# The self-attention loop of a decoder kernel: the order of VectorE's maxima and of TensorE's value products

## The chip, the cores and the metric

The kernel runs on 1 core of one Trainium2 chip. The metric is the device time of one execution in microseconds (us): the median of 3 runs is 796.58 us, the runs lie between 791.53 and 797.67. The profile is of one further execution.

## The reference, cut to what matters

Six sublayers on `x` of shape (2, 256, 512), each added to its input and normalised. The first three are a masked product, a product with the quantised context, and a clustered dense layer. The fourth is the one that the change touches, causal self-attention with 32 heads of 16 and a linear bias by distance:

```python
qkv = hidden_states @ w_attn + b_attn
scores = jnp.einsum('bqhd,bkhd->bhqk', q, k) * SCALE
scores = jnp.where(causal[None, None], scores + bias[None], -jnp.inf)
attn = jax.nn.softmax(scores, axis=-1)
out = jnp.einsum('bhqk,bkhd->bqhd', attn, v).reshape(B, S, HIDDEN)
return out @ w_proj + b_proj
```

The fifth is cross attention to a context of (2, 512, 512), with 8 key and value heads of 128, whose keys are normalised (a root mean square over each head). The sixth adds a product with a base weight and a weighted sum over 8 experts.

## The kernel before, in words

Each engine has its own list of instructions, written out by hand, and the lists meet at semaphores. The order within a list is fixed; an instruction that waits holds up all behind it on its engine.

The self-attention is one loop of eight rounds, i = 0 to 7 (the first and the last written out, the six between in a loop of two rounds per turn). A round treats four heads, as eight units u = 0 to 7. A unit is one head of one batch row: `e = u // 4` is the head pair, `hd = u // 2 % 2` the head in it, `b = u % 2` the batch row. A unit's scores take 128 x 384 numbers: 128 queries by 128 keys, and 128 queries by 256 keys.

In the same loop TensorE computes keys and values of the cross attention: each round one tile of the context (128 rows), by four context halves, n = 0, 1 for keys and n = 2, 3 for values. A half has four chunks, and a chunk is three matmuls (`product`, L1674: the weights and inputs are split into a high and a low part, and low by high, high by low, high by high are summed). A slot, as this text calls it, is what TensorE does from the scores of one unit to those of the next: `scores(u)` (L1859, L1860), two chunks of context (L1876 to L1879), the six matmuls of `probs_values` (L1844), and in slots 0, 1, 4, 5, 6 and 7 four transpositions (`transpose_stack` L1827, `transpose_keys` L1887).

The way of a unit:

1. TensorE: `scores(u)` into bank 1 or 2. It waits until the maxima of unit u - 2 are done (L1858).
2. VectorE: `maxima(u)` (L1373): bias added, negated, stored in `rowp[u % 2]`, with the row maximum. Two instructions.
3. ScalarE: `exponentials(u)` (L832), in place in `rowp`, with the row sums.
4. VectorE: `two_parts(u)` (L1339, L1341): the scaled exponentials as a high and a low 16-bit part, into `phl[u % 2]`. It waits for ScalarE and for the DMA of unit u - 2, which read that buffer (L1337).
5. SP: `transpose_probs` (L398 to L405): a transposing DMA from `phl[u % 2]` to `ptb[u % 2]`. It waits for `two_parts(u)`, and for the value products of unit u - 2, which read that buffer (L402). In each round SP also loads the next context tile, between the DMAs of unit 7 and unit 0 (L411), and in the last round two weights (L414, L417).
6. TensorE: `probs_values(u)` (L1830), two slots behind the scores, into bank 5, which holds the four units of a head pair. The first unit of a pair waits until the row sum of the pair before has read the bank (L1837).
7. VectorE: `rows_sum` (L1347) and `rows_out` (L1354 to L1359) once per head pair: the sum of the three parts of the values, the reciprocal, the output `ao`.

The keys of the context go: halves 0 and 1 on TensorE, square on ScalarE (L841), `key_sum` on VectorE (L1380, L1383), power on POOL (L544), `key_rows` on VectorE (L1391), which frees banks 6 and 7 for halves 2 and 3 (the wait is L1873) and gives what `transpose_keys` reads. ScalarE's copies of the transposed stacks (L810, L813, L814), the square and the exponentials follow each other in one list.

VectorE's list for slot u is in `dve_body` (L1396 to L1413): parts of u - 1, then maxima of u; key sums at u = 2 and 4, key rows at u = 3 and 5; the row sum ahead of the parts at u = 2 (for the pair of the round before) and 6, the row output behind the maxima of the same u.

Behind the last round come the transposition of `ao` (L1937), its split by ScalarE (L901) and VectorE (L1426), and the projection (L1949).

## Time and profile before

| | us |
|---|---|
| median of 3 runs | 796.58 |
| the profiled execution | 800.47 |
| its span, first to last instruction | 798.3 |
| PE busy | 726.6 (91%) |
| DVE busy | 618.6 (77%) |
| ACT busy | 460.8 (58%) |
| POOL busy | 330.8 (41%) |
| self-attention loop, within the span | about 115 to 300 |

The share of busy time is a mean over stages with different limits. PE is TensorE's matmuls and PEld its weight loads, DVE is VectorE, ACT ScalarE, POOL GpSimd, SP the engine that issues the DMAs here (SPq its queue). L12 is line 12 of the kernel. Matmuls are pipelined and their ends are modelled, so that neighbouring ones overlap in the rows: the time of one is best read from start to start. Brackets at the end of a row of a timeline give the idle time of the engine before it and what ended it. TensorE's clock is granted in two levels, 2.4 GHz (1.00) and 1.2 GHz (0.50), and a window's number is the mean.

### The profile page before, as it was taken

Reading aid. Unit: us, or ns where it says so; the run is one execution under the profiler, and the core shown is the slowest. Engines: PE = TensorE matmul, PEld = TensorE weight load, DVE = VectorE, ACT = ScalarE, POOL = GpSimd, SP = SyncE. Lnnn points to the kernel's source line nnn. Section 1 sums busy time; section 2 is a strip of 40 time slices with the busy share of each in tenths; the row PEclk is TensorE's granted clock in tenths of the full one; section 3 lists DMA queues with packets and bytes.
Section 4 is the critical chain, followed back from the end, with each engine's and each line's share of the span. In section 5 each row is a group of like instructions: output and inputs, shape, how many; then the busy total and the mean of one; then the engine's idle time right before and its main releaser. Section 6 shows DMA issues by size and latency. Waiting matters only on the chain.

```text
span 798.3 us, 14142 instructions
## 1 busy us (share of the span) xinstructions
PE 726.6 (91%) x4191; PEld 587.6 (74%) x4191; DVE 618.6 (77%) x1611; ACT 460.8 (58%) x1059; POOL 330.8 (41%) x321
## 2 busy tenths in 40 slices
PE   5798988798899768979999999999999999999895
PEld 2365866666666647768888888888888888888784
DVE  3867768778888764788978878879789788798876
ACT  2842336666766642476666666576566665766610
POOL 0144985545555434334422434244234323412323
PEclk9969997989999967999999999999999999999998
DMA  9720304434434652011101110110011101030101
GB/s 319 250 107 1 131 7 74 84 73 85 90 82 83 130 113 80 0 53 53 54 5 50 53 53 0 53 53 36 17 53 53 50 3 53 0 105 0 42 2 53
DMA packets 73043, 51.92 MB, mean 65 GB/s; under 512 B 52977, under 2 KB 57585, under 8 KB 73009
## 3 DMA queue, kind: packets, MB, share of 16 engines
q1 hardware_dynamic: 73008, 51.50, 23.1%
q8 instruction: 17, 0.28, 0.1%
q14 instruction: 18, 0.14, 0.1%
HBM read 37.86 MB, written 1.05 MB: 49 GB/s over the span
## 4 chain that ended last, share of the span: by engine, by line
PE 58%; DVE 15%; ACT 8%; DMA 8%; issue 7%; POOL 4%; DVEq 0%; SPq 0%; ACTq 0%; POOLq 0%
PE bank L1676 14%; PE bank L1678 14%; PE bank L1677 14%; DMA ptb<-phl 7%; PE bank L2012 7%; PE bank L1699 3%; DVE ptl L1501 2%; DVE phl L1341 2%; DVE phl L1339 1%; ACT wqh L820 1%; DVE px L1486 1%; ACT rowp L832 1%; PE bank L1827 1%; POOL wkl L497 1%; ACT px L953 1%
## 5 line engine op out<-in xcount | busy, mean ns | idle before, releaser
L953 ACT ACTIVATE px<-px,small 128x512 f32<-128x512 f32 x128 | 91.5, 717 | 122.7 <-DVE small L1486 122.7
L606 POOL TENSOR_TENSOR wol<-stg,woh 128x512 fp32r<-128x512 f32 x32 | 40.4, 1298 | 113.5 <-ACT woh L913 113.5
L1501 DVE TENSOR_TENSOR ptl<-bank,pth 128x512 fp32r<-128x512 f32 x128 | 82.1, 683 | 5.6 <-ACT pth L959 4.5
L621 POOL TENSOR_TENSOR small<-small,half 128x4 f32<-128x4 f32 x32 | 36.1, 1128 | 116.3 <-DVE small L1464 116.3
L1486 DVE CUSTOM_DVE_ANT_0 px<-bank,mk 128x512 f32<-128x512 f32 x128 | 82.8, 682 | 1.6 <-PE bank L1678 1.6
L1676 PE MATMUL bank<-ptl,vh 128*128 128x256 f32 x256 | 74.8, 292 | 6.4 <-DVE ptl L1501 3.7
L832 ACT ACTIVATE rowp<-rowp,nrm 128x128 f32<-128x128 f32 (+1 forms) x128 | 57.1, 447 | 39.6 <-DVE nrm L1373 38.9
L1677 PE MATMUL bank<-pth,vl 128*128 128x256 f32 x256 | 72.2, 282 | 0.0
L1678 PE MATMUL bank<-pth,vh 128*128 128x256 f32 x256 | 72.2, 282 | 0.0
L2012 PE MATMUL bank<-cst,px 128*128 128x128 f32 x512 | 69.7, 276 | 1.6 <-DVE px L1495 1.6
L959 ACT ACTIVATE pth<-bank 128x512 fp32r<-128x512 f32 x128 | 69.3, 596 | 1.1 <-PE bank L2012 0.2
L1495 DVE TENSOR_SCALAR px<-px,small 128x512 f32<-128x512 f32 x128 | 62.5, 488 | 4.5
L2012 PEld LDWEIGHTS bank<-cst,px 128*128 128x128 f32 x512 | 56.7, 141 | 6.5 <-DVE px L1495 3.7
L1506 DVE TENSOR_TENSOR otl<-bank,oth 128x256 fp32r<-128x256 f32 x64 | 27.0, 421 | 38.7 <-ACT oth L964 38.3
L1676 PE MATMUL bank<-kl,qth 128*128 128x512 f32 x128 | 55.7, 435 | 0.7 <-DVE qtl L1476 0.7
L1676 PEld LDWEIGHTS bank<-ptl,vh 128*128 128x128 f32 x256 | 48.6, 190 | 9.7 <-issue 8.4
L1676 PE MATMUL bank<-wql,xth 128*128 128x512 f32 x128 | 51.1, 399 | 0.7 <-ACT yb L931 0.7
L1676 PE MATMUL bank<-wol,oth 128*128 128x512 f32 x128 | 50.4, 394 | 1.0 <-issue 1.0
L1677 PE MATMUL bank<-wqh,xtl 128*128 128x512 f32 x128 | 50.5, 395 | 0.0
L1678 PE MATMUL bank<-kh,qth 128*128 128x512 f32 x128 | 50.4, 394 | 0.0
L1678 PE MATMUL bank<-wqh,xth 128*128 128x512 f32 x128 | 50.4, 394 | 0.0
L1844 PEld LDWEIGHTS bank<-v,ptb 128*128 128x128 f16 x384 | 15.4, 100 | 47.0 <-issue 29.1
(249 smaller groups left out, 2151.5 us busy)
## 6 DMA issues: line engine op xcount, KB each, us to landing
stg<-in_wqT SPq DMA_DIRECT2D x8, 1024.0 KB, 5.6
stg<-in_woT SPq DMA_DIRECT2D x8, 1024.0 KB, 5.3
waraw<-in_waT SPq DMA_DIRECT2D x1, 3072.0 KB, 15.7
ctxn<-in_ctx SPq DMA_DIRECT2D x2, 1024.0 KB, 13.7
ctr<-in_ctxT SPq DMA_DIRECT2D x8, 256.0 KB, 2.9
wkraw<-in_wkT SPq DMA_DIRECT2D x1, 2048.0 KB, 7.8
wvraw<-in_wvT SPq DMA_DIRECT2D x1, 2048.0 KB, 7.9
m<-in_m0T SPq DMA_DIRECT2D x2, 512.0 KB, 3.8
```

The lines of the kernel that those rows point to most:

```text
L606: pool.tensor_tensor(wol[:, j, :], stg[:, j, :], woh[:, j, :].bitcast(F32), ALU.subtract)\
L621: pool.tensor_tensor(qpw[:, 4 * slot:4 * slot + 4], qss[:, 4 * slot:4 * slot + 4], half[:, 0:4], ALU.pow)\
L832: act.activation(r, r, ACT.Exp, scale=-1.0, bias=nrm[:, 2 * (u % 2) + q:2 * (u % 2) + q + 1], accum_out=zsum[:, z:z + 1]).then_inc(ex_done, 1)
L953: act.activation(px[k][:], px[k][:], ACT.Exp, scale=-1.0, bias=xmx[:, k:k + 1], accum_out=xz[:, k:k + 1]).then_inc(s_exp, 1)
L959: act.activation(pth[:, :, q * P:(q + 1) * P], bank[2 + q][:].rearrange("p (k q) -> p k q", q=P), ACT.Copy).then_inc(p_high, 1)
L1486: dve.tensor_tensor_reduce(px[k][:], of[:], mk[:, q, :], -1.0, 3e38, ALU.add, ALU.min, xmx[:, k:k + 1]).then_inc(s_max, 1)
L1495: dve.tensor_scalar(px[k][:], px[k][:], xzi[:, k:k + 1], None, ALU.mult).then_inc(p_norm, 1)
L1501: dve.tensor_tensor(ptl[:, :, cols], bank[2 + q][:].rearrange("p (k q) -> p k q", q=P), pth[:, :, cols].bitcast(F32), ALU.subtract).then_i ...
L1676: pe.matmul(into, lh, rl, start=first, stop=False)
L1677: pe.matmul(into, ll, rh, start=False, stop=False)
L1678: return pe.matmul(into, lh, rh, start=False, stop=last)
L2012: ins = pe.transpose(bank[2 + q][:, n * P:(n + 1) * P], px[k][:, n * P:(n + 1) * P], ident)
```

## The change

On VectorE, `maxima(u)` comes ahead of `two_parts(u - 1)` and waits for `two_parts(u - 2)` by a semaphore. The row sum and the row output stand together, one slot later than before (u = 7 and u = 3), behind the key rows. On TensorE, `probs_values` runs three slots behind the scores, not two. The two head pairs write into banks 5 and 4 in turn, and the first unit of a pair waits for the row sum of the pair two before. In the last round, behind slot 7, the remaining products are ordered anew around the last context half. ScalarE, POOL and SP keep their lists.

```diff
--- before.py
+++ after.py
@@ -351,6 +351,7 @@
         QKV_ORDER = (2, 0, 1)
         PAIRS_OF_TILES = ((0, 1), (2, 3))
         SPARE = 5
+        PV_BANK = (5, 4)
         PROJ_BANK = (2, 3, 4, 7)
         AO_BANK = (1, 0, 1, 0)
         NEXT_BANK = (SPARE, 7)
@@ -1345,7 +1346,7 @@
 
                 dve.wait_ge(pv_done, i * 8 + 4 * e + 4)
                 dve.tensor_reduce(orow[:].rearrange("p (a d) -> p a d", d=D1),
-                                  bank[5][:, 0:2 * T * 3 * D1].rearrange("p (a k d) -> p a d k", k=3, d=D1),
+                                  bank[PV_BANK[e]][:, 0:2 * T * 3 * D1].rearrange("p (a k d) -> p a d k", k=3, d=D1),
                                   AX_X, ALU.add).then_inc(pv_out, 1)
 
             def rows_out(i, e):
@@ -1367,6 +1368,8 @@
                     dve.wait_ge(sc_done, i * 8 + u + 1)
                     if u % 2 == 0:
                         dve.wait_ge(bias_ready, i * 4 + u // 2 + 1)
+                    if not (first and u < 2):
+                        dve.wait_ge(phl_ready, i * 8 + (u - 1))
                     dve.sem_inc(dve_passed, 1)
                     for q in range(2):
                         cols = slice(0, P) if q == 0 else slice(P, KQ)
@@ -1394,23 +1397,21 @@
                         .then_inc(k_row, 1)
 
                 for u in range(8):
-                    if u == 6:
-                        rows_sum(i, 0)
-                    if u == 2 and not first:
-                        rows_sum(i - 1, 1)
+                    maxima(u)
                     if u:
                         two_parts(i, u - 1)
                     elif not first:
                         two_parts(i - 1, 7)
-                    maxima(u)
                     if u in (2, 4):
                         key_sum(u // 2 - 1)
-                    if u == 6:
-                        rows_out(i, 0)
-                    if u == 2 and not first:
-                        rows_out(i - 1, 1)
                     if u in (3, 5):
                         key_rows(u // 2 - 1)
+                    if u == 7:
+                        rows_sum(i, 0)
+                        rows_out(i, 0)
+                    if u == 3 and not first:
+                        rows_sum(i - 1, 1)
+                        rows_out(i - 1, 1)
 
             dve_body(0, first=True)
             with dve.Fori(0, CT // 2 - 1) as j:
@@ -1833,15 +1834,15 @@
                 if u % 4 == 0:
                     if isinstance(i, int) and i * 8 + u == 0:
                         pe.wait_ge(v_low, T)
-                    else:
-                        pe.wait_ge(pv_out, i * 2 + e)
+                    elif not (isinstance(i, int) and i == 0):
+                        pe.wait_ge(pv_out, i * 2 + e - 1)
                 for q in range(2):
                     a = (2 * b + q) * 2 + hd
                     blocks = [(0, 0)] if q == 0 else [(1, 0), (2, 1)]
                     steps = [(part, k, kt_) for k, kt_ in blocks for part in range(2)]
                     for n, (part, k, kt_) in enumerate(steps):
                         at_v = (2 * b + kt_) * H1 * 3 * D1 + (2 * e + hd) * 3 * D1
-                        ins = pe.matmul(bank[5][:, a * 3 * D1:(a + 1) * 3 * D1],
+                        ins = pe.matmul(bank[PV_BANK[e]][:, a * 3 * D1:(a + 1) * 3 * D1],
                                         ptb[:, u % 2, (3 * part + k) * P:(3 * part + k + 1) * P],
                                         v3[:, bass.ds(i * (4 * 3 * D1) + at_v, 3 * D1)],
                                         start=n == 0, stop=n == len(steps) - 1)
@@ -1901,10 +1902,10 @@
                         context_half(u // 2, (2, 3) if u % 2 else (0, 1))
                     elif u == 0:
                         context_half(1, (2, 3))
-                    if u >= 2:
-                        probs_values(i, u - 2)
+                    if u >= 3:
+                        probs_values(i, u - 3)
                     elif not first:
-                        probs_values(i - 1, u + 6)
+                        probs_values(i - 1, u + 5)
                     if u < 2:
                         transpose_stack(i * 2 + 1, i * 6 + 2 + u, u)
                     if u == 4:
@@ -1915,10 +1916,11 @@
                         transpose_keys(1)
                 if last:
                     context_half(3, (0, 1))
+                    probs_values(i, 5)
+                    transpose_keys(1)
+                    context_half(3, (2, 3))
                     probs_values(i, 6)
                     probs_values(i, 7)
-                    transpose_keys(1)
-                    context_half(3, (2, 3))
 
             pe_body(0, 0, first=True)
             with pe.Fori(0, CT // 2 - 1) as j:
```

## Rows read from the trace of the kernel before

**Rows 1.** The page: its chain that ended last, by line (share of the span)
```profile
PE bank L1676 14%; PE bank L1678 14%; PE bank L1677 14%; DMA ptb<-phl 7%; PE bank L2012 7%; PE bank L1699 3%; DVE ptl L1501 2%; DVE phl L1341 2%; DVE phl L1339 1%; ACT wqh L820 1%; DVE px L1486 1%; ACT rowp L832 1%; PE bank L1827 1%; POOL wkl L497 1%; ACT px L953 1%
```

**Rows 2.** The chain of waits in order of time: start us, us, what
```profile
153.10 5.11 DMA ptb<-phl
```

**Rows 3.** The instructions on tile ptb: the transposing DMA, ns min/median/max, and its landing
```profile
L404 SPq DMA_TRANSPOSE ptb<-phl x64: 1210/1212/2374, 117.9 to 296.2; - x64
...
DMA to landing us min/median/max: 2.7/2.7/6.2
```

**Rows 4.** TensorE's timeline: start us, us, engine, line, operation, tiles, count, [idle before <- releaser]
```profile
185.38 0.30 PE L1859 MATMUL bank<-kza,qt 128*128 128x128 f32 x1
...
187.70 0.34 PE L1844 MATMUL bank<-v,ptb 128*128 x6 [0.46 <-DMA ptb<-phl]
...
188.44 0.30 PE L1859 MATMUL bank<-kzb,qt 128*128 128x128 f32 x1
...
194.53 0.50 PE L1676 MATMUL bank<-wvl,cth 128*128 128x512 f32 x1 [0.99 <-DVE yb L1391]
...
199.77 0.40 PE L1676 MATMUL bank<-wvl,cth 128*128 128x512 f32 x1
...
201.78 0.31 PE L1859 MATMUL bank<-kzb,qt 128*128 128x128 f32 x1
...
204.18 0.31 PE L1859 MATMUL bank<-kza,qt 128*128 128x128 f32 x1
...
206.94 0.31 PE L1859 MATMUL bank<-kza,qt 128*128 128x128 f32 x1
```

**Rows 5.** VectorE's timeline in the same round, columns the same
```profile
190.57 0.69 DVE L1380 TENSOR_REDUCE nrm<-yb 128x4 f32<-128x512 f32 x1 [0.34 <-ACT yb L841]
...
191.37 0.17 DVE L1354 TENSOR_SCALAR nrm<-nrm 128x8 f32<-128x8 f32 x1
...
193.79 0.68 DVE L1391 TENSOR_TENSOR yb<-bank,nrm 128x512 f32<-128x512 f32 x1
...
198.48 0.69 DVE L1391 TENSOR_TENSOR yb<-bank,nrm 128x512 f32<-128x512 f32 x1
...
199.09 0.56 DVE L1347 TENSOR_REDUCE orow<-bank 128x128 f32<-128x384 f32 x1
...
199.56 0.35 DVE L1339 TENSOR_SCALAR phl<-rowp 128x384 f16<-128x384 f32 x1
...
200.97 0.17 DVE L1354 TENSOR_SCALAR nrm<-nrm 128x8 f32<-128x8 f32 x1
...
201.87 0.36 DVE L1339 TENSOR_SCALAR phl<-rowp 128x384 f16<-128x384 f32 x1
...
205.14 1.07 DVE L1341 SCALAR_TENSOR_TENSOR phl<-rowp,phl 128x384 f16<-128x384 f32 x1
```

**Rows 6.** VectorE's timeline, the second key rows (L1391) of rounds 1, 2 and 6
```profile
150.93 0.69 DVE L1391 TENSOR_TENSOR yb<-bank,nrm 128x512 f32<-128x512 f32 x1
...
175.54 0.69 DVE L1391 TENSOR_TENSOR yb<-bank,nrm 128x512 f32<-128x512 f32 x1
...
263.13 0.69 DVE L1391 TENSOR_TENSOR yb<-bank,nrm 128x512 f32<-128x512 f32 x1
```

**Rows 7.** The DMA queue's timeline: four transposing issues in a row
```profile
193.48 8.40 SPq L404 DMA_TRANSPOSE ptb<-phl  x4
```

**Rows 8.** Timelines of TensorE, VectorE and ScalarE behind the last round
```profile
298.98 0.42 PE L1844 MATMUL bank<-v,ptb 128*128 128x48 bf16 x6 [1.09 <-DMA ptb<-phl]
...
299.44 0.56 DVE L1347 TENSOR_REDUCE orow<-bank 128x128 f32<-128x384 f32 x1 [3.40 <-PE bank L1844]
...
304.68 1.08 ACT L901 ACTIVATE ath<-bank 128x512 fp32r<-128x512 f32 x2
...
306.15 0.77 PE L1676 MATMUL bank<-wpl,ath 128*128 128x512 f32 x1 [2.08 <-DVE atl L1426]
```

**Rows 9.** Windows: us, busy (instructions) of PE, PEld, DVE, ACT, POOL; clock, DMA share, GB/s
```profile
160.00:165.00 5.00, 5.00 (x34) 3.77 (x33) 2.30 (x11) 3.37 (x11) 0.66 (x1) 0.79 0.53 120
```

## The prediction

> **What bounds the kernel now.** I read the page's chain first: three products of the split weights carry 42% and the transposing DMA (L404) 7% [rows 1]. Those 7% lie in one stage, the self-attention loop, from 115 to 300 us. The chain in order of time shows there a returning pattern: DMA, value products, a transposition, ScalarE's copies, VectorE, DMA again. Then TensorE's timeline of one round (i = 3). I call slot u what TensorE does between scores(u) and scores(u+1): scores, two context chunks, six value products, and in six of eight slots a transposition of four. From 185.38 to 206.94 the round takes 21.56 us [rows 4]. Slot 7 (201.78 to 204.18) has no wait and takes 2.40. Slot 0 takes 2.76 and slot 1 takes 3.06; 187.70 shows why: the value products wait for their DMA. At 194.53 the chunk of slot 4 waits 0.99 for the key rows of VectorE (L1391). Chunk 6 starts at 199.77, right behind its scores and without a wait. So two things end last: the DMA of unit 7 in slots 0 and 1, and VectorE's key rows in slot 4.
>
> The chain between them: the transposition of slot 1 ends at 188.44, ScalarE copies and squares, VectorE sums at 190.57, the key rows start at 193.79, the second key rows at 198.48, and chunk 6 comes at 199.77 [rows 4, 5]. VectorE's durations, start to start: parts and maxima of a unit 1.41 (199.56 to 200.97), of which the maxima are 0.55 and the parts 0.86; key sum 0.80 (190.57 to 191.37); key rows 0.61 (198.48 to 199.09); row sum 0.47 (199.09 to 199.56); row output 0.90 (200.97 to 201.87) [rows 5].
>
> **The change, part by part.**
>
> *Value products one slot later.* The cover of the DMA grows by one slot. The landing takes 2.7 us and the issue 1.21 [rows 3]. Slots 0 and 1 lose their waits: (2.76 - 2.40) + (3.06 - 2.40) = 1.02 us per round [rows 4]. TensorE issues the same instructions; nothing is added. The DMA of unit u still waits for the products of u-2, since the transposed tile has two buffers. Both moved by a slot, so from that release to the products of u there are two slots as before, over 4.1 us against 0.16 + 2.7. This is covered while slots are above 1.5 us. The parts of u+2 wait for that landing too: from the release about 3.0, while in the new order they come two slots plus scores (0.4) and maxima (0.55) later, 5 to 5.7. Covered, except in slot 3, where the DMA of unit 0 queues behind the context load on SP; I put 0.2 there.
>
> *Two banks.* The products of a new head pair no longer wait for the row sum of the pair before, but for the one before that. No wait of this kind stands in the round shown, so its worth is zero; it is what lets the row sum move back by a slot.
>
> *Maxima first.* The maxima of u+1 no longer stand behind the parts of u, which wait for ScalarE. But the parts now stand behind maxima that wait for the scores. Costed alone it moves each DMA later by up to 0.55, which the new slot hides. The added wait of the maxima on the parts two units back finds them done; it can cost the overlap of two neighbours, from nothing to 0.15 us at the three of eight units where nothing stands between. VectorE has idle time in slots 0, 1, 2 and 7, so I take zero; TensorE would be who waits.
>
> *Row sum and output moved behind key rows.* Here the change takes and gives. Key rows of slot 3, counted from the end of slot 1: sum at 2.13 (190.57 - 188.44), then 0.80, maxima 0.55, parts 0.86, and 0.61 for the rows, together 4.95. I add 0.2 for the DMA of unit 0 and 0.25 for slowed parts, bounded below by nothing and above by about 0.5, what L1341 takes too long at its worst (1.07 at 205.14, against 0.86 - 0.35 = 0.51 start to start) [rows 5]. That gives 5.4; now it is 193.79 + 0.68 - 188.44 = 6.0. From there to the end of the second key rows now takes 199.09 - 194.40 = 4.7. The change puts row sum and output, 0.47 + 0.90, between them, and takes out 0.1 in which VectorE waited: 5.95. So the second rows end at 11.35 after slot 1. TensorE reaches chunk 6 earlier than that: two slots of 2.40 behind chunk 4, at 10.3. So a **new wait of about 1.1 us appears in slot 6**, and chunk 6 starts at 11.4, against 11.33 now (199.77 - 188.44). From there to the end of the next slot 1: 2.01 (to 201.78), then 2.40 for each of slots 7, 0 and 1: 9.21. The round is 20.6 instead of 21.56, 0.95 less: of all that is loosened only the waits of slots 0 and 1 are won. Six passages between rounds give 5.7, the one into the last round 0.6.
>
> *Late landings.* Round 1 to 2 takes 175.54 - 150.93 = 24.6, round 2 to 3 takes 22.9, and the three after them (263.13 - 198.48) / 3 = 21.55 [rows 5, 6]. Excess 3.1 and 1.4. The first has a DMA of 5.11 us [rows 2], 2.4 too long, and behind it a clock of 0.79 of full [rows 9]. A slot of 2.40 more cover takes that up, but the parts two units on wait for the landing too. Of 4.5 I take 2.5; ends 0 and 4.5. If the clock, which falls to its 1.2 GHz level for a part of that window, stays up, another 0.5 of this comes. The Trainium skill, "TensorE: Matmul & The Clock Gate", section "HAM oscillation", says that products waiting at each tile for a transfer lose the full clock time and again. By that rule the whole 4.5 would come back and the sum be 2.0 larger.
>
> *Last round.* Its slots 4 to 7 hold one chunk each and it is set by landings that share the queue with two weight loads (the longest 6.2 us [rows 3]). The moved row output costs VectorE 1.37 there, the earlier products win about that: zero, between -1.5 and +2. But behind it the order changes: context half 3 is now ahead of the products of units 6 and 7. Now 7.17 us pass between the last products and the projection (298.98 to 306.15) [rows 8], since key transposition, six matmuls at the low clock, and three copies of ScalarE come after. In the new order only this follows: 0.46 to the row sum, 1.37 for sum and output, 0.8 for a transposition at the low clock (0.41 in slot 1 at the full one), 0.2 of handing over, and 1.47 from ScalarE's copy to the projection (304.68 to 306.15). That is 4.3, and 2.9 are won. Lower end zero, if ScalarE is late.
>
> **Sum.** 5.7 + 0.6 + 2.5 + 2.9 = 11.7, say 12 us. The profiled execution took 800.5 us and would take 788.5. It stands 3.9 above the median of 796.58, so the median goes to 784.6.
>
> **Rivals.**
>
> *A, slower.* VectorE becomes the bound and the new slot 6 wait grows. Place: from the key rows to the second key rows. It decides when this stretch passes 6.9 us instead of 5.95; then the round is longer than now. For it: maxima that wait for scores hold up parts, and slowed parts (0.5 each) may fall three or four times into it, where I have next to none. Price at 8.3 us: 1.4 more than now in seven rounds, 9.8; if the late landings give nothing and the end gives nothing, 806. Against: VectorE shows gaps elsewhere in the round. Chance 0.13.
>
> *B, more gained.* The key rows come sooner than I worked out and TensorE sets the pace: six slots of 2.40 and two of 2.05 (a slot less the 0.41 of its transposition, rounded) are 18.5, with 0.9 of waits left 19.4. Seven rounds win 2.1 instead of 0.9: 8 more, 777. For it: the wait of 0.99 in slot 4 could go. Against: row output stands in the way. Chance 0.17.
>
> *C, no difference.* The transposing DMAs follow one another, and a unit cannot be faster than a landing: 2.7 by 8 is 21.6, just the round of now. Then only the end is won: 793.7. Against it stand four issues in 8.40 us, (8.40 - 1.21) / 3 = 2.40 apart, with landings of 2.7 [rows 3, 7]. They overlap. The Trainium skill, "DMA: Bandwidth & Descriptors", section "Anatomy of one DMA", gives about 2.0 us of each transfer to set-up and completion. It would leave 0.7 us in which the transfers exclude one another, and the trace agrees as far as 2.40 goes. To this case I also count a gain lost again in later stages. Chance 0.20.
>
> **How the numbers follow.** The forecast has 0.50, with its own range of 779 to 791. A change below 1% (8.0 us) cannot be told from none here: 788.6 and 804.6 are the limits. Faster: 0.43 of the forecast and 0.17 of B, 0.60. Same: 0.07 and 0.20 of C, 0.27. Slower: 0.13. The range 776 to 795 holds the forecast, C, and most of B; it leaves out A and B's lower tail.
>
> **What would show it.** Value products without a DMA wait in slots 0 and 1; a round of 20.6; a wait on L1391 of about 1 us in slot 4 and a new one of about 1.1 in slot 6; 4.3 us from the last products to the projection. If slot 6 shows no wait, the stretch of 5.95 was wrong and B holds. If parts wait for landings in every slot, C. If chunk 6 waits over 2 us, A.

## The result

The changed kernel takes 802.18 us (median of 4 runs, 801.88 to 802.59), the kernel before 795.92 in the same comparison (791.53 to 797.67). The ratio is 1.0087 with a 95% interval of [1.0046, 1.0129]: slower, by 6.3 us, where 12 us less were forecast. One warning for all that follows: what lies outside the loop took 599.0 to 605.8 us in the profiled executions, with no pattern by kernel. So times are compared by medians, and stretches of the loop by their own rows. From the first scores to the first matmul of the projection (L1677 with `wpl`) the loop takes 193.2 us before and 199.4 after, in one profiled execution each. These 6.2 us are as much as the medians differ by; the spans of the two executions differ by 1.8 only, for the rest took 605.1 before and 600.7 after. Of the 6.2, 1.5 are in round 0 (22.47 to 23.98), 5.4 in rounds 1 to 6 (mean 22.24 to 23.14), and the last round with its end gives 0.7 back.

After the change lines stand one to three numbers further down: parts L1340 and L1342, row sum L1348, row output L1355 to L1360, maxima L1376, key rows L1394. The page of the changed kernel, busy times and the chain:

```profile
PE 717.4 (90%) x4191; PEld 583.9 (73%) x4191; DVE 632.5 (79%) x1611; ACT 459.9 (57%) x1059; POOL 329.9 (41%) x321
...
PE 54%; DVE 21%; issue 8%; ACT 5%; POOL 5%; DMA 5%; SPq 1%; DVEq 1%; POOLq 0%; ACTq 0%
PE bank L1677 15%; PE bank L1679 14%; PE bank L1678 14%; PE bank L2014 6%; DMA ptb<-phl 3%; DVE phl L1342 3%; DVE ptl L1502 2%; DVE phl L1340 2%; DVE rowp L1376 2%; DMA ctxn<-in_ctx 2%; DVE px L1487 1%; ACT wqh L821 1%; POOL wkl L498 1%; DVE yb L1394 1%; ACT px L954 1%
```

The transposing DMA, 7% of the chain in [rows 1], is down to 3%. The parts rose from 2% and 1% to 3% and 2%, and the maxima (L1376) and the key rows (L1394) have come in. TensorE's timeline of the changed kernel for the round of [rows 4]: the first scores behind slots 1, 6, 7, 0 and 1, and every wait:

```profile
184.30 0.30 PE L1860 MATMUL bank<-kzb,qt 128*128 128x128 f32 x1
186.50 0.34 PE L1845 MATMUL bank<-v,ptb 128*128 x6 [0.36 <-DMA ptb<-phl]
...
189.43 0.35 PE L1845 MATMUL bank<-v,ptb 128*128 x6 [0.83 <-DMA ptb<-phl]
...
191.00 0.50 PE L1677 MATMUL bank<-wvl,cth 128*128 128x512 f32 x1 [0.75 <-DVE yb L1394]
...
198.29 0.50 PE L1677 MATMUL bank<-wvl,cth 128*128 128x512 f32 x1 [2.42 <-DVE yb L1394]
...
200.35 0.30 PE L1860 MATMUL bank<-kzb,qt 128*128 128x128 f32 x1
202.62 0.31 PE L1860 MATMUL bank<-kza,qt 128*128 128x128 f32 x1
204.87 0.30 PE L1860 MATMUL bank<-kza,qt 128*128 128x128 f32 x1
207.13 0.30 PE L1860 MATMUL bank<-kzb,qt 128*128 128x128 f32 x1
```

Slots 7, 0 and 1 take 2.27, 2.25 and 2.26 with no wait, as forecast (2.40 each). The time is lost in slot 6: 2.42 us for the second key rows, where nothing was waited for before. From 184.30 to 207.13 the round takes 22.83 us. VectorE's timeline, and GpSimd's where it lies beside, show why:

```profile
190.27 0.68 DVE L1394 TENSOR_TENSOR yb<-bank,nrm 128x512 f32<-128x512 f32 x1
190.87 0.54 DVE L1348 TENSOR_REDUCE orow<-bank 128x128 f32<-128x384 f32 x1
191.34 0.41 DVE L1355 TENSOR_SCALAR nrm<-nrm 128x8 f32<-128x8 f32 x1
191.68 1.29 POOL L482 TENSOR_TENSOR ctl<-ctr,cth 128x512 fp32r<-128x512 f32 x1
191.79 0.20 DVE L1357 RECIPROCAL nrm<-nrm 128x8 f32<-128x8 f32 x1
192.15 0.97 DVE L1360 TENSOR_TENSOR ao<-orow,nrm 128x128 f32 x1 [0.17 <-DVE nrm L1357]
193.05 0.28 DVE L1376 CUSTOM_DVE_ANT_0 rowp<-bank,bias 128x128 f32<-128x128 f32 x1
...
194.46 0.68 DVE L1383 TENSOR_REDUCE nrm<-yb 128x4 f32<-128x512 f32 x1
...
195.56 0.29 DVE L1376 CUSTOM_DVE_ANT_0 rowp<-bank,bias 128x128 f32<-128x128 f32 x1 [0.22 <-issue]
...
196.12 0.35 DVE L1340 TENSOR_SCALAR phl<-rowp 128x384 f16<-128x384 f32 x1
196.40 0.83 POOL L552 TENSOR_TENSOR bias<-cst 128x384 f32<-128x384 f32 x1
196.51 1.13 DVE L1342 SCALAR_TENSOR_TENSOR phl<-rowp,phl 128x384 f16<-128x384 f32 x1
197.56 0.68 DVE L1394 TENSOR_TENSOR yb<-bank,nrm 128x512 f32<-128x512 f32 x1
...
201.05 0.29 DVE L1376 CUSTOM_DVE_ANT_0 rowp<-bank,bias 128x128 f32<-128x128 f32 x1 [1.39 <-PE bank L1861]
```

Key rows to second key rows is 7.29 us (190.27 to 197.56). The row output takes 1.71 (191.34 to 193.05) where [rows 5] had 0.90, since its last line, 0.29 elsewhere, ends only just behind GpSimd's context split (192.97). The parts take 1.44 (196.12 to 197.56) where 0.86 is their undisturbed length, since L1342 ends only behind GpSimd's bias at 197.23. The key sum and its gap take 1.10 (194.46 to 195.56) where it was 0.80.

What VectorE waits for, by line, over five rounds (142.86 to 255.22 before, 140.77 to 256.75 after; busy, mean ns, idle before and its releasers). First the kernel before, then the changed one:

```profile
L1341 DVE SCALAR_TENSOR_TENSOR phl<-rowp,phl 128x384 f16<-128x384 f32 x40 | 27.0, 676 | 1.4
L1373 DVE CUSTOM_DVE_ANT_0 rowp<-bank,bias 128x128 f32<-128x128 f32 x80 | 25.1, 349 | 2.1 <-PE bank L1860 2.0
L1339 DVE TENSOR_SCALAR phl<-rowp 128x384 f16<-128x384 f32 x40 | 16.7, 416 | 11.0 <-ACT rowp L832 8.1 <-DMA ptb<-phl 2.3
...
L1359 DVE TENSOR_TENSOR ao<-orow,nrm 128x128 f32 x10 | 2.9, 293 | 2.5 <-DVE nrm L1356 2.5
```

```profile
L1342 DVE SCALAR_TENSOR_TENSOR phl<-rowp,phl 128x384 f16<-128x384 f32 x41 | 30.0, 732 | 1.4
L1376 DVE CUSTOM_DVE_ANT_0 rowp<-bank,bias 128x128 f32<-128x128 f32 x80 | 25.3, 353 | 13.8 <-PE bank L1861 9.6 <-issue 1.8 <-DVE phl L1342 1.6
L1340 DVE TENSOR_SCALAR phl<-rowp 128x384 f16<-128x384 f32 x40 | 17.0, 424 | 0.1
L1360 DVE TENSOR_TENSOR ao<-orow,nrm 128x128 f32 x10 | 7.0, 701 | 2.0 <-DVE nrm L1357 2.0
```

The parts' 8.1 us of waiting for ScalarE are gone; the maxima now wait 13.8, of which 9.6 for scores, for the most part those that TensorE issues behind slot 6's wait. The parts stand behind them. So the round has become a loop through VectorE's list: from the maxima at 177.99 to those at 201.05 VectorE waits for another engine, where the profile names one, only once for more than 0.1 us. That is the last 1.39 us, for scores that stood behind slot 6's wait for VectorE.

### The profile page after: what moved, and what is told of

It is laid out like the page before. It is cut to its first block, busy times and chain, and to the rows that moved or that the text cites. A ratio compares the mean times of both kernels' runs of the same rounds, so it can differ in the third digit from the quotient of the medians.

```text
span 800.1 us, 14157 instructions
## 1 busy us (share of the span) xinstructions
PE 717.4 (90%) x4191; PEld 583.9 (73%) x4191; DVE 632.5 (79%) x1611; ACT 459.9 (57%) x1059; POOL 329.9 (41%) x321
## 3 DMA queue, kind: packets, MB, share of 16 engines
q1 hardware_dynamic: 73008, 51.50, 22.9%
HBM read 37.86 MB, written 1.05 MB: 49 GB/s over the span
## 4 chain that ended last, share of the span: by engine, by line
PE 54%; DVE 21%; issue 8%; ACT 5%; POOL 5%; DMA 5%; SPq 1%; DVEq 1%; POOLq 0%; ACTq 0%
PE bank L1677 15%; PE bank L1679 14%; PE bank L1678 14%; PE bank L2014 6%; DMA ptb<-phl 3%; DVE phl L1342 3%; DVE ptl L1502 2%; DVE phl L1340 2%; DVE rowp L1376 2%; DMA ctxn<-in_ctx 2%; DVE px L1487 1%; ACT wqh L821 1%; POOL wkl L498 1%; DVE yb L1394 1%; ACT px L954 1%
## 5 line engine op out<-in xcount | busy, mean ns | idle before, releaser
L954 ACT ACTIVATE px<-px,small 128x512 f32<-128x512 f32 x128 | 91.5, 716 | 121.7 <-DVE small L1487 121.7
L1677 PE MATMUL bank<-ptl,vh 128*128 128x256 f32 x256 | 74.8, 292 | 5.6 <-DVE ptl L1502 3.7
L1376 DVE CUSTOM_DVE_ANT_0 rowp<-bank,bias 128x128 f32<-128x128 f32 (+1 forms) x128 | 40.5, 353 | 21.4 <-PE bank L1861 15.5
L1677 PE MATMUL bank<-kl,qth 128*128 128x512 f32 x128 | 56.1, 439 | 0.6 <-DVE qtl L1477 0.6
L1677 PEld LDWEIGHTS bank<-ptl,vh 128*128 128x128 f32 x256 | 48.6, 190 | 8.7 <-issue 7.4
L1677 PE MATMUL bank<-wql,xth 128*128 128x512 f32 x128 | 51.0, 399 | 0.7 <-ACT yb L932 0.7
L1677 PE MATMUL bank<-wol,oth 128*128 128x512 f32 x128 | 50.3, 393 | 1.0 <-issue 1.0
```

Source lines behind the costliest of these rows:

```text
L954: act.activation(px[k][:], px[k][:], ACT.Exp, scale=-1.0, bias=xmx[:, k:k + 1], accum_out=xz[:, k:k + 1]).then_inc(s_exp, 1)
L1376: dve.tensor_tensor_reduce(rowp[:, u % 2, cols], bank[1 + u % 2][:, cols], bias[:, u // 2 % 2, cols], -1.0, 3e38, ALU.add, ALU.min, nrm[:, ...
L1677: pe.matmul(into, lh, rl, start=first, stop=False)
```

## The experiments

Two theories. **V**: VectorE's list up to the second key rows holds slot 6, and what was put into it (row output, waiting maxima, stretches beside GpSimd) is the loss. **D**: the transposing transfers and the third slot are the loss. The table gathers what was measured; a ratio is against the kernel before on the same chip; the runs were spread over several chips, so two changed versions are best compared by their ratios. The last three columns come from one profiled execution each: the mean of rounds 1 to 6, from key rows to second key rows (mean of the same rounds), and VectorE's busy time in them. How far one execution can be off shows in four pairs of versions whose rounds 1 to 6 are the same program: 22.24 and 22.09 (before, with the tail), 23.14 and 23.53 (changed, with the split moved), 21.51 and 22.11, 21.61 and 21.21. A difference of up to 0.6 us a round, 3.6 over six, says nothing by itself; VectorE's busy time differs by 1.2 at most in these pairs.

| kernel | time us | ratio [95%] | round | stretch | VectorE |
|---|---|---|---|---|---|
| before | 793.6 to 795.9 | 1 | 22.24 | 4.78 | 107.5 |
| changed | 802.18 | 1.0087 [1.0046, 1.0129] | 23.14 | 7.32 | 117.9 |
| before, maxima first | 826.18 | 1.0384 [1.0322, 1.0445] | 26.61 | 6.71 | 115.1 |
| changed, old VectorE order | 797.49 | 1.0025 [0.9996, 1.0055] | 22.76 | 6.95 | 115.5 |
| changed, light bias | 797.07 | 1.0028 [0.9999, 1.0058] | 22.68 | 6.77 | 109.2 |
| before, light bias | 791.09 | 0.9943 [0.9910, 0.9976] | 21.07 | 4.57 | 103.7 |
| before, tail alone | 797.99 | 1.0015 [0.9985, 1.0044] | 22.09 | 4.81 | 106.3 |
| changed, context load later | 806.76 | 1.0138 [1.0100, 1.0176] | 23.93 | 7.77 | 119.6 |
| changed, output moved | 797.78 | 1.0023 [0.9993, 1.0052] | 22.23 | 6.64 | 119.1 |
| old order, output moved | 794.94 | 0.9994 [0.9971, 1.0017] | 22.28 | 5.48 | 110.2 |
| output moved, key rows between | 803.19 | 1.0116 [1.0066, 1.0166] | 23.57 | 7.14 | 121.7 |
| the same, old order | 806.62 | 1.0151 [1.0101, 1.0201] | 24.14 | 7.04 | 118.3 |
| changed, split after output | 800.51 | 1.0085 [1.0049, 1.0120] | 23.53 | 7.33 | 118.9 |
| before, ScalarE's bias | 794.86 | 1.0001 [0.9966, 1.0036] | 21.51 | 4.72 | 103.5 |
| changed, ScalarE's bias | 797.08 | 1.0034 [1.0002, 1.0067] | 22.36 | 6.67 | 108.1 |
| old order, output moved, ScalarE's bias | 794.70 | 0.9995 [0.9970, 1.0021] | 22.72 | 5.54 | 105.0 |
| before, tail, ScalarE's bias | 793.90 | 0.9982 [0.9956, 1.0008] | 22.11 | 4.79 | 104.5 |
| changed, output moved, ScalarE's bias | 791.49 | 0.9942 [0.9913, 0.9971] | 21.61 | 5.62 | 108.2 |
| the same, split after output | 789.05 | 0.9916 [0.9884, 0.9948] | 21.21 | 5.62 | 107.8 |

**1. The two halves of the change.** Maxima first alone, with its wait, on the kernel before (products two slots behind, one bank):

```diff
                 for u in range(8):
+                    maxima(u)      # with the wait on phl_ready, i * 8 + (u - 1)
...
                     elif not first:
                         two_parts(i - 1, 7)
-                    maxima(u)
```

> The kernel before with one part of the change: maxima(u) ahead of two_parts(u - 1), with the new wait on the parts two units back; value products two slots behind and one bank as before. Before is 795.9 us, after 802.2. Theory V (VectorE's list is full between the transposition of slot 1 and the second key rows, and waits and slowed parts on it set the round): each DMA starts up to 0.55 us later with no third slot to cover it, and the waits cost about 0.2 us a unit, so 0.5 to 1.5 us a round more than before: 800 to 808 us. Rival D (the loss comes from the third slot and its two-buffer ring of DMAs, and the order on VectorE is harmless): 793 to 797 us.

It took 826.18 us, 31 more than before, beyond both expectations. Its TensorE and VectorE timelines, in order:

```profile
187.70 0.35 PE L1846 MATMUL bank<-v,ptb 128*128 x6 [2.23 <-DMA ptb<-phl]
188.55 0.46 PE L1861 MATMUL bank<-kzb,qt 128*128 128x128 f32 x1
...
189.56 0.29 DVE L1375 CUSTOM_DVE_ANT_0 rowp<-bank,bias 128x128 f32<-128x128 f32 x1 [2.72 <-PE bank L1862]
...
193.14 0.29 DVE L1375 CUSTOM_DVE_ANT_0 rowp<-bank,bias 128x128 f32<-128x128 f32 x1 [1.85 <-PE bank L1862]
```

That is a closed circle: the parts of u stand behind the maxima of u + 1, these wait for the scores, the scores stand on TensorE behind the products of u - 2, and these wait for a DMA that in turn waits for parts. From 142 to 255 us, some four rounds of 26.6, the products wait 19.8 us for DMAs and the maxima 28.1 for scores; over the same stretch of the kernel before the products wait 7.0 and the maxima 2.0. With the third slot, and what came with it, the same order costs 5 us and not 31.

The other half, with VectorE's old order of parts and maxima and no new wait:

```diff
-                    maxima(u)
                     if u:
                         two_parts(i, u - 1)
                     elif not first:
                         two_parts(i - 1, 7)
+                    maxima(u)
```

> The changed kernel with VectorE's old order, two_parts(u - 1) and then maxima(u), and without the new wait; value products three slots behind, two banks, row sum and output behind the key rows, and the new end of the last round as in the change. Theory V: the waits of 0.2 us a unit go and the parts no longer stand behind maxima that wait for the scores, but row sum and output are still between the two key rows: 794 to 800 us, below the changed kernel by at least 2 us. Rival D: the third slot is what costs, so 801 to 804 us as the changed kernel.

797.49, as V said: the maxima first, with their new wait, cost 4.7 us of the 6.3, and the runs of the two kernels do not overlap (796.4 to 799.8 against 801.9 to 802.6). The edit takes away order and wait together; neither was run alone. Three slots, two banks, moved row output and tail together gain nothing; the third slot was never run without the others. The waits of the products on DMAs are gone (7.0 us over five rounds before, none here); the value slots wait 13.1 us for the key rows instead of 4.8.

**2. Is it GpSimd beside VectorE?** From the third head on the bias is computed in 8 of its 384 columns, so the output differs and only the time counts. In the changed kernel and in the kernel before:

```diff
-                pool.tensor_tensor(bias[:, slot, :], cst[:, K_REL:K_REL + KQ], ...
+                pool.tensor_tensor(bias[:, slot, 0:w], cst[:, K_REL:K_REL + w], ...   # w = 8
```

> The changed kernel with GpSimd's bias of a head (0.83 us, four a round) cut to 8 of 384 columns from the third head on, so the bias of later heads is wrong; semaphores and order are the same. Theory V with slowed parts as its main term (the sum of VectorE's slowed time in the stretch is some 2 to 3 us a round, of it the bias about half): 1 to 1.5 us a round, 791 to 796 us. If VectorE is bound by its list and its waits and not by slowing: 799 to 802 us. Rival D: no change, 801 to 803 us.

> The kernel before with the same cut of GpSimd's bias. It is the yardstick for the run on the changed kernel. Its chain passes through two slowed parts a round (0.5 us each, one of them beside the bias): theory V expects 0.5 us a round, 791 to 795 us, so less than the cut gives the changed kernel. If it gains as much as the changed kernel does, slowed parts are not what tells the two apart.

5.1 and 3.9 us less (0.6% each). The changed kernel's 797.07 lies in none of its three ranges, between the first two; the other met its range. The two kernels gain nearly the same, so the bias as such does not tell them apart; the stretch between the key rows stays at 6.8 in the changed kernel. That points at the row output in it, and does not yet show it.

**3. Four moves on the changed kernel and the one before.** The tail alone, on the kernel before:

```diff
                     probs_values(i, 6)
-                    probs_values(i, 7)
                     transpose_keys(1)
                     context_half(3, (2, 3))
+                    probs_values(i, 7)
```

> The kernel before with the changed order of the last round's end alone: unit 7's products behind the last two value slots and the second key transposition, nothing else. The prediction's term for the tail (2.9 us) says 791.5 to 793 against 795 for before. If the end is held by VectorE's row output beside GpSimd's split, as the changed kernel's trace shows (6.07 us where 4.3 was forecast, 7.17 before), it gives 1 us or less: 793.5 to 795.5.

797.99 is outside both expectations, and the median shows nothing: its runs lie from 793 to 800, those before from 790 to 802. Its trace has 5.09 us from the last products to the projection, against 7.17 in [rows 8], so the order works; but it cannot be told apart in the time.

SyncE's load of the context tile two units later (`u == 2` for `u == 0`), against the wait of slot 3:

> The changed kernel with SyncE's load of the context tile put two units later in its queue (unit 2 instead of unit 0), so that it no longer stands ahead of the transpositions that slots 2 and 3 wait for (0.36 and 0.83 us a round). Theory V (VectorE's list between the two key rows ends the round, slot 6 waits for it): the time won in slots 2 and 3 is waited for again in slot 6, 801 to 803. Rival D (transposing transfers and their ring set the round of the third slot too): 6 rounds by 0.8 to 1.2 us come back, 795 to 798.

806.76, outside both. The products' DMA waits fell from 2.7 to 1.2 us over five rounds, as wanted, but the wait on the key rows rose from 16.2 to 20.2. ScalarE waits 8.8 us for the tile, and GpSimd's split follows later (195.03 instead of 191.68), nearer to the second key rows. Nothing won in slot 3 is kept: V in this, with a surcharge neither theory named.

The row sum and output of the preceding round's second pair moved behind the second key rows, with only the short scaling left at `u == 3`, on the changed kernel and on the one with the old order. In both, ScalarE's exponentials now wait for the scaling and no longer for the whole output, which loosens one wait more:

```diff
                     if u == 3 and not first:
-                        rows_sum(i - 1, 1)
-                        rows_out(i - 1, 1)
+                        rows_scale(i - 1, 1)
+                    if u == 5 and not first:
+                        rows_sum(i - 1, 1)
+                        rows_out(i - 1, 1, False)
```

> The changed kernel with the row sum and the row output of the preceding round's second pair (0.90 and 1.71 us in its trace) moved out from between the two key rows, behind the second of them; only the 0.1 us scaling of the sums stays, for ScalarE waits on it. Everything else as in the changed kernel. Theory V: second key rows come 2.6 us earlier, slot 6's 2.4 us wait goes, part of it comes back as a wait of the next scores on VectorE: 1 to 1.7 us a round over 6 to 7 rounds, 791 to 796. Rival D: the transfers or the list as a whole hold it, 799 to 803.

> The same move of the row sum and output, on the version with the products three units behind but VectorE's old order (parts ahead of the maxima, 797.5 us). Theory V: slot 6's 0.8 us and part of slot 4's 1.8 us go, 0.5 to 1 us a round, 790 to 794, the fastest of all. Rival D: 796 to 799.

4.4 and 2.6 us less. V has the direction in both, but 797.78 and 794.94 lie between the ranges of V and D, and the old order did not become faster than the kernel before. In the new place the last line of the output takes 0.29 us. VectorE's busy time does not fall, though (119.1 against 117.9): what was won is filled otherwise, as VectorE's and GpSimd's timelines of the first of these kernels show:

```profile
193.25 1.41 POOL L482 TENSOR_TENSOR ctl<-ctr,cth 128x512 fp32r<-128x512 f32 x1
193.54 1.53 DVE L1342 SCALAR_TENSOR_TENSOR phl<-rowp,phl 128x384 f16<-128x384 f32 x1
```

Now the parts run into the context split and take 1.53 instead of 0.56.

**4. Key rows ahead of the parts.** In units 3 and 5 the order becomes maxima, key rows, parts, on both kernels with the output moved:

```diff
                     maxima(u)
+                    if u in (3, 5):
+                        key_rows(u // 2 - 1)
                     if u:
                         two_parts(i, u - 1)
...
-                    if u in (3, 5):
-                        key_rows(u // 2 - 1)
```

> The changed kernel with the row output moved as before (797.8 us), and now the key rows put between the maxima and the parts of units 3 and 5, instead of behind the parts. Nothing is added or taken away. Theory V (the value slots wait for VectorE's key rows, 0.83 and 1.48 us a round in that version's trace, and the parts can wait since the products run three behind): both waits go, 1.5 to 2.3 us a round over 7 rounds, 782 to 788, until VectorE's list as a whole (19.8 us a round) is the bound. Rival D, transfers: the parts of units 2 and 4 come 0.7 us later, the products wait for their transposition instead, 795 to 800.

> The same on the version with VectorE's old order (794.9 us): units 3 and 5 run maxima, key rows, parts, all other units parts, maxima. Theory V: 780 to 787. Rival D: 793 to 798.

Both theories failed, and the time rose: 803.19 and 806.62, 5.4 and 11.7 more than without the edit. Both key rows moved by the same step, so the stretch between them still holds the same list, now 7.1 us long: the parts of unit 2 came to lie beside three instructions of GpSimd, and the key rows now wait for its power, 5.1 us in ten waits. The first key rows came earlier, but it is the second that slot 6 waits for (1.17 us in this round), and the products wait again for their DMAs (8.4 us from 142 to 257 us against 4.7 in the version without the edit). Why this adds up to more than a microsecond a round is only partly accounted for by these waits.

**5. GpSimd's work elsewhere.** The loop's biases made by ScalarE, in all columns, behind every second unit's exponentials (608 ns each there, 827 on GpSimd):

```diff
-                head_bias(i * 4 + 2, 0)       # and the three others, on GpSimd
...
+                    if u % 2 and not (last and u > 3):
+                        act.activation(bias[:, u // 2 % 2, :], cst[:, K_REL:K_REL + KQ], ACT.Copy,
+                                       scale=cst[:, bass.ds(m + K_SLOPE, 1)]).then_inc(bias_ready, 1)
```

On the kernel before, on the changed one, on the changed one with the output moved, and on the old order with the output moved; the fifth has neither third slot nor maxima first, but the tail:

> The kernel before with the head biases of the loop (four a round, 0.83 us each on GpSimd) made by ScalarE behind every second unit's exponentials, in the same columns and with the same result. If GpSimd's reads and writes slow VectorE's elementwise lines, as light biases did (3.9 us less), and ScalarE's 4 x 0.4 to 0.6 us a round fit its idle time: 790 to 793. Rival, ScalarE's exponentials stand on the chain and come later: 796 to 802.

> The changed kernel with the loop's biases made by ScalarE, and nothing else. If the two parts of the loss add (row output's place 4.4 us, contention the rest of 10.7): 795 to 797. If the row output between the key rows is the bound and contention only counts through it: 797 to 800, the stretch from first to second key rows stays near 7 us where the version with both edits shows 5.0 to 5.4.

> The changed kernel with the row output behind the second key rows (797.8 us) and the loop's biases made by ScalarE. Contention as the cause: VectorE's busy time over six rounds falls from 119 to 108 or less, 786 to 791. Chain as the cause: 794 to 798.

> Products three units behind, VectorE's old order, row output behind the second key rows (794.9 us) and the loop's biases made by ScalarE. If GpSimd beside it was what used up the third slot's gain: VectorE's busy time over six rounds falls from 110 to about 104 us, rounds to 21 us or less, 784 to 789. If the chain from the scores to the key rows sets the round whatever it costs: the wait of the value slots on the key rows stays near 12 us over five rounds, 791 to 795 like the kernel before with ScalarE's bias.

> The kernel before with ScalarE's bias and the new order of the last round's end: neither the third slot nor the maxima first. Both did little alone in the medians (794.9 and 798.0 against 794.7) though their traces show the loop 4.8 and 2.6 us shorter. If those are real: 787 to 791. If not: 793 to 797.

The kernel before gains nothing by ScalarE's bias (794.86, between the two expected ranges), where the light bias gave 0.6%. VectorE is relieved alike (103.5 and 103.7 us busy), but the parts wait 13.0 us for exponentials from 133 to 269 us, 10.3 with the light bias: so the bias in ScalarE's list seems to cost what its absence from GpSimd's gives. The version with the tail took 793.90: the shorter loops in the two traces were spread of single executions, as its "if not" had said.

Only one is faster: the changed order, output moved, ScalarE's bias, 791.49 us, ratio 0.9942 [0.9913, 0.9971], 10.7 under the changed kernel and half a microsecond above the range for contention as the cause. Its VectorE timeline:

```profile
184.71 0.68 DVE L1400 TENSOR_TENSOR yb<-bank,nrm 128x512 f32<-128x512 f32 x1
185.31 0.63 DVE L1356 TENSOR_SCALAR nrm<-nrm 128x8 f32<-128x8 f32 x1
...
186.79 0.56 DVE L1344 SCALAR_TENSOR_TENSOR phl<-rowp,phl 128x384 f16<-128x384 f32 x1
187.27 0.68 DVE L1389 TENSOR_REDUCE nrm<-yb 128x4 f32<-128x512 f32 x1
...
189.21 0.56 DVE L1344 SCALAR_TENSOR_TENSOR phl<-rowp,phl 128x384 f16<-128x384 f32 x1
189.68 0.68 DVE L1400 TENSOR_TENSOR yb<-bank,nrm 128x512 f32<-128x512 f32 x1
```

Key rows to second key rows is 4.97 in this round, with both second parts at their bare 0.56 (only the scaling, 0.63, is still long); over the six rounds it is 4.97 to 6.92, 5.62 in the mean. ScalarE's bias alone on the changed kernel leaves 6.67 and 797.08, on the border of its two ranges. From the changed kernel the output's move gives 4.4 us, ScalarE's bias 5.1 and both 10.7: the two are about equally large and add, and only with both is the new order faster than the kernel before. With the old order both edits give 794.70, on the same chip. What the maxima first are worth thus depends on the rest: 4.7 us lost in the changed kernel, 2.8 lost with the output moved, 3.2 won with both edits (791.49 against 794.70; their intervals still overlap by a hair, so this gain is likely and not shown). With the old order VectorE's busy time fell too, from 110 to 105, but the value slots' wait on the key rows stayed at 11.8 us, as the chain theory had said. That one step, parts waiting for exponentials ahead of the next maxima, is what the third slot cannot hide (16.0 us of `DVE phl L1342 <- ACT rowp` in its waits from 140 to 260 us, 8.1 in the kernel before); this is read from the waits and not shown by an edit.

**6. GpSimd's split behind the last output**, on the changed kernel and on the fastest:

```diff
             pool.wait_ge(kv_done, 4 * CT)
+            pool.wait_ge(o_out, 2 * CT)
             wq_low(0)
```

> The changed kernel with GpSimd's split of the query weights behind the last row output instead of behind the last context product. If GpSimd beside it is what makes the last sum's scaling and the row output 1.23 and 1.00 us long, these two go to 0.2 and 0.3 to 0.5 us and from the last products to the projection 6.07 us become 4.3 to 4.9; in the time 1 to 1.7 us, 800 to 802. Rival: these lengths come from somewhere else, 6 us stay and 802.

> The changed kernel with the row output behind the second key rows, the biases made by ScalarE (791.5 us) and GpSimd's split of the query weights behind the last row output (1.7 us alone, 6.07 us down to 4.23 in the trace). If these add: 789 to 790.5, the fastest, 0.6 to 0.8% under the kernel before. If not: 791 to 793.

VectorE's timeline behind the last round, first the changed kernel, then with the edit:

```profile
303.08 1.23 DVE L1355 TENSOR_SCALAR nrm<-nrm 128x8 f32<-128x8 f32 x1
304.34 0.20 DVE L1357 RECIPROCAL nrm<-nrm 128x8 f32<-128x8 f32 x1
304.65 1.00 DVE L1360 TENSOR_TENSOR ao<-orow,nrm 128x128 f32<-128x128 f32 x1
```

```profile
305.59 0.16 DVE L1356 TENSOR_SCALAR nrm<-nrm 128x8 f32<-128x8 f32 x1
305.78 0.20 DVE L1358 RECIPROCAL nrm<-nrm 128x8 f32<-128x8 f32 x1
306.09 0.29 DVE L1361 TENSOR_TENSOR ao<-orow,nrm 128x128 f32<-128x128 f32 x1
```

In the trace it is as expected: the scaling 1.23 to 0.16, the output 1.00 to 0.29, last products to projection 6.07 to 4.23. In the time of the changed kernel it cannot be seen (1.0085 against 1.0087). On top of the others it gave the fastest version, **789.05 us, ratio 0.9916 [0.9884, 0.9948]**; its interval overlaps that without the edit, so that the last step adds is likely, not shown.

## Why the prediction was wrong

Rival A had the mechanism, the place and nearly the size (806 against 802.18), at a chance of 0.13: it was to decide from 6.9 us between the key rows, and 7.3 were measured; "over 2 us" in slot 6 was its mark, and 2.42 stood there. That its price comes so near is in part luck: the 806 took 8.3 us between the key rows and nothing won elsewhere, where 7.3 were measured and some 2 us won in two other places; and it had no loss in round 0, where 1.5 came. The steps of the forecast:

- **DMA covered by a third slot: right.** Slots 7, 0 and 1 at 2.26 without a wait; slots 2 and 3 waited 0.36 and 0.83, where 0.2 had been put for slot 3.
- **Two banks at zero: right.** No wait of that kind.
- **Maxima first at zero: wrong.** I read VectorE's idle time in slots 0, 1, 2 and 7 as reserve. The largest part of it (8.1 of 19.7 us in five rounds) was the wait of the parts for the exponentials, and what took its place was a wait of the maxima for scores (9.6 of 15.0). These come late, behind slot 6's wait, and from there VectorE works through its list without a pause up to the next key sum, which comes 3.31 us after slot 1 (184.30 to 187.61) instead of the 2.13 I carried over from [rows 5]. In units where nothing stands between, the maxima also wait 0.17 to 0.29 us for the parts before them and lose an overlap of 0.08, where I had put 0 to 0.15 in all. The experiments price the order, with its wait, at 4.7 us with the third slot and at 31 without. This loss and the next are not independent: with output and bias out of the way the same order seems to gain 3.2.
- **Row sum and output: the form right, the size wrong.** First key rows 6.65 us behind slot 1 where 5.4 was forecast; stretch 7.29 where 5.95 was. Of the 1.34 too little, 0.81 is the row output, 1.71 for 0.90: its price was taken from a place where GpSimd was idle, and it was moved beside a bias and the context split. The parts behind a bias and the longer key sum are the remainder. Taken out of the stretch in the experiments, the output gives 4.4 us of the median back. Chunk 6 came 13.99 after slot 1 instead of 11.4, and the round took 22.83 instead of 20.6. I bounded the slowed parts by 0.5 and counted half of one, though [rows 5] showed L1341 at 1.07; the row output was not bounded at all.
- **Late landings, 2.5: some 0.9 came.** By the second key rows, as in [rows 6], round 1 to 2 takes 23.56 (150.94 to 174.50) instead of 24.6, and 2 to 3 takes 23.06 (to 197.56) instead of 22.9: the new wait of slot 6 stands in these rounds too. The low clock of [rows 9] is not gone but comes earlier: 1.00 in the same window, but 0.81 from 150 to 155 and 0.85 from 155 to 160, and from 140 to 165 the mean is 0.93 in both kernels. So nothing of the 0.5 for the clock came, and the further 2.0 that were to come by the rule cited for it did not either.
- **Round 0 and the last:** round 0, which I had not costed, lost 1.5; the last round without its end, put at zero, lost 0.4.
- **Tail 2.9: 1.1 came in the trace.** 6.07 us instead of 4.3, because GpSimd's split of the query weights starts on the last context product and now falls on the last output. Put behind it, 4.23: the step was worked out rightly, with one engine's list left out. In the medians neither the tail alone nor this edit can be seen.
- **A citation in rival C.** The section of the Trainium skill from which it takes 2.0 us, "Anatomy of one DMA", describes transfers that GpSimd issues; those here are SyncE's, and no run shows how their 2.7 us divide.

VectorE's busy time says it in one number: 10.4 us more over six rounds (107.5 to 117.9), for the same instructions. The output's last line has 5.0 of it (3.5 to 8.5), the scaling 1.9, the parts some 4. So the step that failed is the sum for VectorE's list between TensorE's scores and the second key rows: lengths were carried over from other places, and the wait for scores was put at nothing.

## What to carry to other kernels

Before an instruction is moved, look at what the other engines do at its new place: a duration belongs to a place, not to an instruction. Idle time of an engine in front of a wait is not reserve; before the order of two waits is exchanged, ask whether what feeds the second is itself behind the first. And edits that without each other did nothing or harm (the third slot with the old order, the maxima first, the bias on another engine) gave 0.6 to 0.8% together, once the output was out of the stretch that set the round: undo the parts of a failed change one by one before giving it up.

## What the runs showed of the hardware

Some VectorE instructions that start beside a GpSimd instruction end only behind its end, and at a fixed distance. Of the 62 second parts (two inputs in SBUF) that start from 118 to 300 us of the changed kernel, the 33 that start with no GpSimd instruction beside them take 0.56 us. One beside GpSimd's power takes 0.56 too. The 28 others take 0.63 to 1.51, and each ends 0.41 or 0.42 us behind the GpSimd instruction that ran at its start. The last line of the row output ends 0.14 or 0.15 us behind it (13 instances, 0.46 to 0.97 us instead of 0.29). GpSimd's power of 128 x 4 numbers, though it takes over 1 us, made none of them longer; why is not shown. The key rows and the row sum, which read PSUM, take 0.68 and 0.54 wherever they stand. The Trainium skill, "SBUF — State Buffer", section "Who interferes with whom", says that two SBUF inputs contend with a GpSimd instruction that reads SBUF, and that the ports which VectorE and GpSimd share are locked exclusively. The trace agrees, except for the power.

It is not only two inputs: the first part reads one tile in SBUF, takes 0.35 us, and in 17 instances took 0.51 to 1.07 and ended 0.21 or 0.22 us behind GpSimd's instruction. The scaling of 128 x 8 numbers, 0.17 us alone, took 0.22 to 1.05 in 14 instances and ended 0.03 behind; behind the last round it took 1.23, and 0.16 with the split moved away. The same section says that `tensor_scalar`, which both are, can contend in its two-port modes; both agree with that.

A wait of VectorE on its own instruction just before is not free either. Neighbours of the changed kernel's loop with no such wait overlap by 0.07 to 0.09 us in the rows (190.27 + 0.68 against 190.87). The second part starts 0.03 or 0.04 us behind the end of the first, for which it waits, in all 62 instances; so does the reciprocal behind the scaling. The output's last line starts 0.10 to 0.23 behind the reciprocal, and the maxima 0.17 to 0.29 behind the parts where nothing else holds them (13 instances). In these last two the program waits for more than one semaphore; whether that makes the difference was not tried.
